# Router product with the tokens stationary, tile copies on two engines, and an altered start

**Profile.** One profiled execution on the slowest core, in us unless ns is written; L12 is line 12 of the kernel. 1 busy time (PEld: TensorE's weight loads), 2 busy tenths in 40 slices (PEclk: granted clock), 3 DMA queues, 4 the chain that ended last, 5 costly groups with the idle time before them and its releaser, 6 DMA issues. The chain is left out here.

```text
span 527.9 us, 7540 instructions; the slowest of 8 cores (511.8 to 527.9 us)
## 1 busy us (share of the span) xinstructions
PE 417.6 (79%) x2618; PEld 334.3 (63%) x2618; DVE 324.5 (61%) x698; ACT 223.6 (42%) x351; POOL 123.9 (23%) x129
## 2 busy tenths in 40 slices
PE   4826497999779999556599999997878785889684
PEld 4516386988669889346488764654444474878572
DVE  4773545645346453359926249486877746899656
ACT  2705243544325543423421634435247224785740
POOL 0003021332213312111410014143343603263300
PEclk9775887999879999968989998999799888899979
DMA  7993644726257104175734601306400512799721
GB/s 210 293 289 88 208 139 158 191 78 176 90 182 245 67 26 142 45 241 155 107 80 121 169 0 45 78 1 173 177 2 18 204 40 39 194 292 314 250 91 46
DMA packets 20385, 72.08 MB, mean 137 GB/s; under 512 B 3870, under 2 KB 5534, under 8 KB 17744
## 3 DMA queue, kind: packets, MB, share of 16 engines
q1 hardware_dynamic: 15968, 58.89, 37.6%
q0 software_dynamic: 4336, 12.19, 8.6%
HBM read 54.69 MB, written 9.96 MB: 122 GB/s over the span
## 5 line engine op out<-in xcount | busy, mean ns | idle before, releaser
L1079 DVE TENSOR_TENSOR gu_lo<-gu_raw,gu_hi 128x704 fp32r<-128x704 f32 (+1 forms) x69 | 65.8, 986 | 17.4 <-ACT gu_hi L832 17.0
L731 POOL DMA_INDIRECT y_rows<-y_sb,result_row x26 | 27.9, 1073 | 130.9 <-ACT y_sb L910 104.7
L721 POOL DMA_INDIRECT rows<-h_rows,token_row x27 | 30.3, 1122 | 110.0 <-DVE result_row L1217 77.5
L832 ACT ACTIVATE gu_hi<-gu_raw 128x704 fp32r<-128x704 f32 (+1 forms) x76 | 53.4, 753 | 3.3 <-DMA gu_raw<-w_gu 3.3
L1278 DVE TENSOR_TENSOR rowsT_lo<-ps,rowsT_hi 128x512 fp32r<-128x512 f32 x28 | 19.3, 689 | 56.1 <-ACT rowsT_hi L885 56.1
L1530 PE MATMUL ps<-dn_hi,actsT_hi 128*128 128x512 f32 x84 | 29.0, 458 | 31.2 <-issue 19.6
L1530 PE MATMUL ps<-gu_hi,rowsT_hi 128*128 128x352 f32 x224 | 52.6, 359 | 0.4 <-issue 0.4
L910 ACT ACTIVATE y_sb<-ps 128x512 f32<-128x512 f32 x28 | 16.7, 597 | 81.8 <-PE ps L1530 65.6
L1043 ACT ACTIVATE pair<-ps 128x1024 f32<-128x1024 f32 x32 | 32.7, 1025 | 36.1 <-PE ps L1815 35.7
L1530 PE MATMUL ps<-gu_lo,rowsT_hi 128*128 128x352 f32 x224 | 47.2, 334 | 0.0
L1405 DVE TENSOR_REDUCE block_max<-ps 128x4 f32<-128x512 f32 x64 | 41.7, 685 | 8.4 <-PE ps L1775 8.1
(11 more groups left out here) (166 smaller groups left out, 812.8 us busy)
## 6 DMA issues: line engine op xcount, KB each, us to landing
gu_raw<-w_gu SPq DMA_DIRECT2D x16, 1408.0 KB
dn_raw<-w_dn SPq DMA_DIRECT2D x16, 768.0 KB
pair<-y_rows SPq DMA_DIRECT2D x10, 512.0 KB, 4.2
gu_raw<-w_attn SPq DMA_DIRECT2D x4, 1024.0 KB
kst<-kT_hi SPq DMA_DIRECT2D x24, 128.0 KB, 2.4
x_sb<-x SPq DMA_DIRECT2D x4, 512.0 KB, 7.6
h_rows<-h_sb SPq DMA_DIRECT2D x6, 256.0 KB, 8.8
kst<-kT_lo SPq DMA_DIRECT2D x12, 128.0 KB, 2.4
```

The lines of the kernel that those rows point to most:

```text
L721: nc.gpsimd.indirect_dma_start(out=rows[:, slot, :], out_offset=None, in_=h_rows, in_offset=bass.IndirectOffsetOnAxis(ap=token_row[:, e, k ...
L731: nc.gpsimd.indirect_dma_start(out=y_rows, out_offset=bass.IndirectOffsetOnAxis(ap=result_row[:, e, k:k + 1], axis=0), in_=y_sb[:, slot, : ...
L832: nc.scalar.activation(gu_hi[:, j % 2, cols], gu_raw[place][:, cols], ACT.Copy).then_inc(gu_hi_done, 1)
L1079: v.tensor_tensor(gu_lo[:, j % 2, cols], gu_raw[raw_place(j)[0]][:, cols], gu_hi[:, j % 2, cols].bitcast(F32), ALU.subtract).then_inc(gu_l ...
```

**Old kernel.**

| what | value |
|---|---|
| time, median of 3 runs | 527.67 us (526.01 to 529.77) |
| span of the profiled execution, slowest core | 527.9 us |
| spans of the eight cores | 511.8 to 527.9 us |
| PE busy | 417.6 us (79%) |
| DVE busy | 324.5 us (61%) |
| ACT busy | 223.6 us (42%) |
| GpSimd busy | 123.9 us (23%) |
| DMA mean over the span | 137 GB/s |

**Task.**

```python
def block(x):                                   # x: (2, 1024, 512) float32
    x = x + 0.5 * ffn(layernorm(x))             # 8 experts, 2 chosen per token
    x = x + attention(layernorm(x))             # 16 heads, blocks of 128 keys
    return x + 0.5 * ffn(layernorm(x))          # the same weights again

def ffn(h):
    logits = h @ router_w.T                     # (tokens, 8)
    probs = softmax(logits)
    vals, idx = top_k(probs, 2)
    combine = scatter(idx, vals / vals.sum(-1, keepdims=True))
    for each expert e:                          # hidden size 352
        gate, up = split(h @ gate_up[e].T)
        out += combine[:, e] * ((silu(gate) * up) @ down[e].T)
    return out
```

**Modification.** The router product is turned round: the transposed tile is the stationary operand and the eight router columns are the moving one, so that the logits come out with tokens on partitions, tile by tile. The copy of logitsT and the transposes back are dropped. In the first FFN, DVE copies tiles 2 to 6 from PSUM and ACT the others; in the second, ACT copies both. The high part of expert 0's first weights is computed by ACT behind its tile copies, the low part by DVE at the end of the routing. The first pair of x tiles is loaded ahead of the constants.

```diff
+    HT_BY_DVE = ((2, 3, 4, 5, 6), ())
...
-            sp.dma_start(const[:], consts).then_inc(const_in, 16)
-            sp.dma_start(router[:], w_router).then_inc(const_in, 16)
-            sp.dma_start(key_rows[STACK:MAXIMA, :], key_blocks).then_inc(const_in, 16)
             for n in range(TT // PER):
                 tiles = slice(n * PER, (n + 1) * PER)
                 sp.dma_start(x_sb[:, tiles, :], x_tiles[:, tiles, :]).then_inc(x_in[n], 16)
+                if n == 0:
+                    sp.dma_start(const[:], consts).then_inc(const_in, 16)
+                    sp.dma_start(router[:], w_router).then_inc(const_in, 16)
+                    sp.dma_start(key_rows[STACK:MAXIMA, :], key_blocks).then_inc(const_in, 16)
...
# ScalarE
-                    if j == 1:
-                        act.wait_ge(gu_lo_done, GU_CHUNKS)
...
-                if n:
-                    for t in pairs[n - 1]:
+                for t in pairs[n - 1] if n else []:
+                    if t not in HT_BY_DVE[0]:
                         hT_of(0, t)
                 normalize(0, n + 1, tiles)
             for t in pairs[-1]:
-                hT_of(0, t)
+                if t not in HT_BY_DVE[0]:
+                    hT_of(0, t)
+            split_gu(0)
             route(0)
...
# VectorE
+            def hT_of(m, t):
+                dve.wait_ge(hT_full, (0, TT)[m] + t + 1)
+                hT_buffer_free(dve, m, t)
+                v.tensor_copy(hT_tile(m, t), ps[:, HT_BANK + t % 2, :].rearrange("p (c q) -> p c q", q=P)).then_inc(hT_copied_dve, 1)
...
-                for n in range(T // PER):
-                    dve.wait_ge(routed, (0, TT)[m] // PER + n + 1)
-                    v.tensor_copy(logitsT[:, n * PER * P:(n + 1) * PER * P], ps[0:NE, ROUTE_BANK + n % 2, 0:PER * P]
-                                  ).then_inc(logitsT_copied, 1)
-                    if m == 0 and n in (0, 1):
-                        split_gu(0, (EARLY, LATE)[n])
-                dve.wait_ge(logits_full, m + 1)
+                dve.wait_ge(routed, (0, TT)[m] + T)
                 link(v.tensor_copy(logits[:, ts, :], ps[:, LOGITS_BANK, 0:T * NE].rearrange("p (t e) -> p t e", e=NE)))
...
                 list_rows(m, FIRST_LISTS[m] - 1)
+                if m == 0:
+                    split_gu(0)
...
             rstd(slice(TT - PER, TT))
-            hi_first()
+            for t in HT_BY_DVE[0]:
+                hT_of(0, t)
             route(0)
...
# TensorE
+                def route(t):
+                    wait_hT(pe, m, t)
                     for c in range(KC):
-                        mm = pe.matmul(ps[0:NE, ROUTE_BANK + n % 2, 0:PER * P], router[:, c, :], hT[:, done % 2, c, :],
+                        mm = pe.matmul(ps[:, LOGITS_BANK, t * NE:(t + 1) * NE], hT_tile(m, t)[:, c, :], router[:, c, :],
                                        start=c == 0, stop=c == KC - 1)
                     mm.then_inc(routed, 1)
...
-                    if n >= 2:
-                        pe.wait_ge(hT_copied, n - 1)
+                    if t >= 2:
+                        wait_hT(pe, m, t - 2)
+                    elif m:
+                        for last in range(TT - 2, TT):
+                            wait_hT(pe, 0, last)
                     transpose_h(ps[:, HT_BANK + t % 2, :], h_tile(m, t)).then_inc(hT_full, 1)
-                    if t % PER == PER - 1 and t >= PER:
-                        route(t // PER - 1)
-                route(T // PER - 1)
-                pe.wait_ge(logitsT_copied, ((0, TT)[m] + T) // PER)
-                for t in range(T):
-                    mm = pe.transpose(ps[:, LOGITS_BANK, t * NE:(t + 1) * NE], logitsT[:, t * P:(t + 1) * P], ident[0:NE, 0:NE])
-                mm.then_inc(logits_full, 1)
+                    if t:
+                        route(t - 1)
+                route(T - 1)
```

More of the change, by code:

```diff
@@ L279, in macaron_block @@
             hT = sb(moe, "hT", [P, 2, KC, PER * P])
-            logitsT = y_sb[0:NE, :, :].rearrange("e n d -> e (n d)")
             logits = sb(moe, "logits", [P, TT, NE])
@@ L340, in macaron_block @@
         ROWS_BANK, GATE_BANK, UP_BANK, ACTS_BANK, Y_BANK = 0, 1, 3, 5, 6
-        HT_BANK, LOGITS_BANK, WARM_BANK, PREFIX_BANK, ROUTE_BANK = 1, 3, 4, 5, 6
+        HT_BANK, LOGITS_BANK, WARM_BANK, PREFIX_BANK = 1, 3, 4, 5
         VALUE_BANK, SCORE_BANK, OUT_BANK = 5, 1, 5
@@ L365, in macaron_block @@
         rows_hi, silu_done, acts_hi, y_copied = sem("rows_hi"), sem("silu_done"), sem("acts_hi"), sem("y_copied")
-        hT_copied = sem("hT_copied")
+        hT_copied, hT_copied_dve = sem("hT_copied"), sem("hT_copied_dve")
         unit_hi, query_hi, values_copied = sem("unit_hi"), sem("query_hi"), sem("values_copied")
@@ L371, in macaron_block @@
         dve_step, setup_done = sem("dve_step"), sem("setup_done")
-        logitsT_copied = sem("logitsT_copied")
         var_ready, ln_ready, shifted_ready = sem("var_ready"), sem("ln_ready"), sem("shifted_ready")
@@ L387, in macaron_block @@
         unit_full, hT_full, routed = sem("unit_full"), sem("hT_full"), sem("routed")
-        logits_full, prefix_full, table_full = sem("logits_full"), sem("prefix_full"), sem("table_full")
+        prefix_full, table_full = sem("prefix_full"), sem("table_full")
         values_full = sem("values_full")
@@ L398, in unit_bank, with wait_hT, hT_buffer_free, hT_tile @@
             return ps[:, BANK_OF[u], :]
+        def wait_hT(engine, m, t):
+            of_dve = [(i, n) for i in range(2) for n in HT_BY_DVE[i]]
+            of_act = [(i, n) for i in range(2) for n in range(TILES[i]) if (i, n) not in of_dve]
+            if (m, t) in of_dve:
+                engine.wait_ge(hT_copied_dve, of_dve.index((m, t)) + 1)
+            else:
+                engine.wait_ge(hT_copied, of_act.index((m, t)) + 1)
+        def hT_buffer_free(engine, m, t):
+            n = (0, TT)[m] + t
+            if n >= 2 * PER:
+                engine.wait_ge(routed, n - 2 * PER + 1)
+        def hT_tile(m, t):
+            n = (0, TT)[m] + t
+            return hT[:, n // PER % 2, :, n % PER * P:(n % PER + 1) * P]
         def wait_drained(engine, u):
@@ L865, in hT_of @@
             def hT_of(m, t):
[L866 to L872, removed]
+                act.wait_ge(hT_full, (0, TT)[m] + t + 1)
+                hT_buffer_free(act, m, t)
+                nc.scalar.activation(hT_tile(m, t), ps[:, HT_BANK + t % 2, :].rearrange("p (c q) -> p c q", q=P),
+                                     ACT.Copy).then_inc(hT_copied, 1)
             def route(m):
```

**Predicted.** The prediction took the serial hand-over of eight tiles among PE, ACT and DVE before any expert as the bound. Gains of 1.5, 3, 0.5 and 1.7 us summed to 6.7 us, mostly reaching the end: 521.5 us, range 517 to 527.

**Outcome.** New time over old: 1.0108, so slower.

| what | before | after |
|---|---|---|
| median time | 527.15 us (525.49 to 530.63, 9 runs) | 533.61 us (530.97 to 553.04, 9 runs) |
| ratio to before, 95% interval | | 1.0108 (1.0078 to 1.0137) |
| span of the profiled execution, slowest core | 527.9 us | 532.4 us |
| LDWEIGHTS busy on that core | 334.3 us (x2618) | 344.8 us (x2648) |

The kernel became slower by 1.1%, about 5.7 us.

What follows compares the result with a forecast made beforehand.

Steps and rivals of the forecast that it cites:

- a narrow product needs about eight weight loads: First routing, logits after the last tile copy: 0.9 us per tile, tail of about 4 us shrinking to about 1, gaining 3 us.
- x is issued about 1.2 us earlier: Start of the kernel: x loads earlier with less company, second pair still behind the constants; counted as 1.5 us gained.
- Five of eight tile copies moved to VectorE: First routing: ACT loses five of eight copies, DVE makes them after its last statistics, PE nearly the limit; 0.5 us gained.
- The second routing, with two tiles: Second routing: loses half of its product, the cast and the transposes; about 1.7 us gained.
- just fits: DVE after the lists: four pieces of the first weights' lower part take 3.3 us, against an idle 3.63 us.
- The strongest way to be slower: Experts' stage: third expert's late weights cost another stall like the 7.33 us one, second x pair late too: 530 us; slower 0.07.

**Why the prediction was wrong.**

Forecast were 521.5 us and a gain; measured were 533.61 us and a loss of 1.08% (0.78 to 1.37). The main cause is that the narrow router product ran at TensorE's low clock. With that product alone put into the kernel before, the ratio was 1.0156; with it alone taken out of the changed kernel it was 0.9996 (0.996 to 1.0032); and with it kept, but its eight columns moved sixteen times over, which kept the clock high, 0.9963 (0.9917 to 1.001). A smaller cost comes from the place of the code, as told below.

- **The step that failed: "a narrow product needs about eight weight loads; at the transposes' 0.11 us each that is 0.9 us per tile, and only the last one is left behind the last copy".** By it the tail, from the last tile copy to the logits, was to shrink from about 4 us to 1, a gain of 3 us, and the other seven products were counted at nothing. The price was a row of the high clock. In the changed kernel PE stood at 1.2 GHz from 20 to 34 us on all eight cores (granted clock 0.50, before 0.87 to 0.99), a load took 0.22 us and a tile's product 1.78 us. The tail did shrink, from 4.07 to 2.62 us as means of the cores; but PE, at 2.45 us a tile, became the limit of the tiles ahead of it, the last copy ended 3.5 us later (29.2 us in place of 25.7), and the first logits came at 31.8 us, against 29.7. When the same products moved their eight columns sixteen times over, with as many loads, the clock kept to 0.78 to 0.90, a tile's loads took 0.97 us, the last copy ended at 25.0 us, the tail took 1.25 us and the logits came at 26.2 us: the arithmetic held for the high clock, and the clock was taken for granted.
- **What the sum had no term for: PE's program grew by 46 instructions ahead of the experts.** With it came a stop of about 2 us, with the low clock behind it, in the experts' stage of every core at 191 to 201 us; the two results around it took 17.8 us in place of 14.6. The same number of idle instructions in the kernel before made the same stop and a ratio of 1.0051 (1.0024 to 1.0078), about 2.7 us. The kernel with repeated columns has those instructions and that stop too (18.3 us for the two results), which may be why, 3.5 us ahead of the kernel before at the first logits, it gained nothing that can be measured.
- **"x is issued about 1.2 us earlier": 1.5 us were counted, none came.** The load was issued 1.4 us earlier and the first pair's statistics start about 1 us earlier, but the pair's reciprocal stands behind the second pair's statistics in VectorE's program, and these start at 9.31 us before and after, because the second pair is still loaded behind the constants. The prediction named that order and counted the gain all the same.
- **Five of eight tile copies moved to VectorE, counted as 0.5 us: not measured alone.** With the router product put back to the wide form, the moved copies, the late split and the earlier x together brought the first logits 0.8 us forward and no time that can be measured.
- **The second routing, with two tiles, counted as about 1.7 us: 1.3 came and 1.2 were given back.** The logits follow the statistics by 6.8 us in place of 8.0, but the narrow product leaves PE at the low clock on four of the eight cores, and the 28 warm-up matmuls behind it, which the ranking's matmuls queue behind, then take 5.0 to 6.2 us in place of 3.4.
- **The late split "just fits": right.** VectorE ended it 0.46 us ahead of its next work.
- **The strongest way to be slower, the late load of expert 2's weights and another long stop on "issue": right in sign by luck, wrong in cause.** The load did move from 34.5 to 47.3 us, but the late split alone in the kernel before took 0.9972 (0.9935 to 1.0008) of its time, and the long stop ahead of the first down product, 6.7 us as a mean of the cores before, was 6.8 us after.

What stays open: why the clock falls at 15 to 19 us in the changed kernel and is not back before about 50 us, where the kernel before had it back at 19 to 22 us, beyond that moving 128 columns in place of eight prevents it; and what the changed kernel would take with no such stop, because eight idle matmuls in the changed kernel removed the stop at 200 us, brought a smaller one at 71 us, and left the ratio at 1.0116, from three runs that lie 7 us apart. Nor does any run have the narrow product at the high clock without the stop.

**What to carry to other kernels.**

A duration of PE is a duration at one clock level: look up the granted clock of the stretch it is taken from, and ask whether the change leaves PE doing the same kind of work there. Work that is saved by turning wide matmuls into many narrow ones can cost more than it saves, as here, and the matmuls behind it can inherit the lower clock. Instructions added in one stage move the program of all later ones; a difference in an untouched stage, at one place on every core and with "issue" as its releaser, is to be tested with idle instructions before anything else is blamed.

**What the runs showed of the hardware that was not expected.**

- PE can be busy and at the low clock: 12.24 of 14 us busy by the profile, with a granted clock of 0.50. Moving sixteen times as many columns made each tile's product faster, 0.97 us of weight loads in place of 1.78.
- A stop of about 2 us inside one accumulation, between two weight loads, can come of the position of the program alone: 46 idle instructions some 170 us earlier made it in the kernel before, and 16 more removed it from the changed kernel. Packets of program are loaded at that place with and without the stop, so their presence does not tell.
